# Recurrence of the next group spread over this group's stages, 14 of its 32 units ahead of the expert stage

### What is the reference?

```python
dt = softplus(dt_low @ W_dt.T + b_dt);  A = -exp(A_log)
def step(h, inp):                       # over the 128 tokens
    dA  = exp(dt_t[..., None] * A)
    dBx = dt_t[..., None] * B_t[:, None, :] * x_t[..., None]
    h = dA * h + dBx
    y = einsum('bdn,bn->bd', h, C_t)
    return (h, y)
y = ys + xconv * Dp
x = _layernorm(x + (y * silu(z)) @ W_out.T)
x = _layernorm(x + xattn0(x, ctx)); x = _layernorm(x + experts(x))
x = _layernorm(x + attn1(x));       x = _layernorm(x + xattn1(x, ctx))
x = _layernorm(x + ffn(x))
```

### What does the change do?

Units are counted half by half (all 16 states of the first, then of the second), and a `slot` holds what each engine does for one unit. The chains of attention steps become `s1`, `x1` and the next group's `x0` in one. Slots -1 to 13 of the group after next stand at steps 45 to 53 of the chain, two a step at its end, slots 14 to 28 among the experts, and slots 29 to 36 at steps 0 to 14 of the next chain, followed there by output projection and normalisation (`TAIL`), the projections of the group after next (`PRE_BODY`) and the feed-forward layer (`FFN`). B is spread once per unit; the input is written in place in PSUM, and the decays lie in SBUF. Banks of PSUM are given out anew.

```diff
-NS, NP, NT = 3, 4, 2
-ND, NM, NCS = 3, 3, 4
+NS, NP = 2, 4
+NE, NO = 3, 2
+NX, NDA, NH, NHC, NCS = 2, 4, 4, 5, 4
+CHAINS = {FIRST: [("x0", 0)], BODY: [("s1", 0), ("x1", 0), ("x0", 1)], NO_PRE: ..., LAST: [("s1", 0), ("x1", 0)]}
+EARLY = {-1: 45, 0: 46, 1: 47, 2: 48, 3: 48, 4: 49, 5: 49, 6: 50, 7: 50, 8: 51, 9: 51, 10: 52, 11: 52, 12: 53, 13: 53}
+MOE_SLOT = len(EARLY) - 1
+MOE_END = MOE_SLOT + 15
+CHAIN_SLOTS = dict(zip(range(MOE_END, LAST_SLOT + 1), (0, 2, 4, 6, 8, 10, 12, 14)))
+TAIL = dict(gate=15, out=(16, 17), add=18, stats=19, var=20, seed=21, newton=22, norm=(23, 24), turn=25, copy=26)
+PRE_BODY = dict(conv=(18, 19, 20, 21, 22, 23, 24, 25), z0=27, silu=28, low=29, bc=30, dt=(31, 32), ...)
+FFN = dict(hidden=(38, 39, 40, 41), relu=(39, 40, 41, 42), out=43, add=44, seed=45, norm=47)
...
-        S = [ps[:, i, :] for i in (4, 5, 0)]
-        P = ps[:, 1, :]
-        PTS = [PT, MS]
-        O = [ps[:, 2, :], ps[:, 3, :]]
-        MY = ps[:, 2:4, :]
-        DECAYS = [ps[:, i, :] for i in (4, 5, 0)]
-        MBB = ps[:, 6, :]
+        S = [ps[:, i, :] for i in (0, 1)]
+        PT, P, O = (ps[:, i, :] for i in (2, 3, 4))
+        R, MY = [ps[:, i, :] for i in (5, 6)], ps[:, 7, :]
...
 @block.tensor
+            def spread_b(g, i):
+                if i == 0:
+                    pe.wait_ge(m_bc, g + 1)
+                    pe.wait_ge(m_abs, g * 2 + 2)
+                if i >= NX:
+                    pe.wait_ge(m_h, g * UNITS + i - NX + 1)
+                n = i % STATE
+                nc.tensor.matmul(R[i % NX], sel[:, n:n + 1].to_broadcast([PARTS * 2 * STATE, 128]), bc[:, :],
+                                 start=True, stop=True).then_inc(m_bb, 1)
+            def add_y(g, i):
+                pe.wait_ge(m_hc, g * UNITS + i + 1)
+                nc.tensor.matmul(MY, ident, hc[i % NHC][:, :], start=False,
+                                 stop=(i % STATE == STATE - 1)).then_inc(m_y, 1)
+            def slot(g, i, before=None):
+                if i + 1 < UNITS:
+                    spread_b(g, i + 1)
...
                 def transposes(k):
                     after_step(pe, chain, g, "e", k)
-                    if k >= NT:
-                        after_step(pe, chain, g, "pt", k - NT)
+                    if k >= 1:
+                        after_step(pe, chain, g, "pt", k - 1)
...
                 def values(i):
-                    if i >= 2:
-                        after_seq(pe, chain, g, "r", i - 2)
+                    if i >= 1:
+                        after_seq(pe, chain, g, "r", i - 1)
...
                     if k + NS - 1 < steps:
                         scores(k + NS - 1)
+                    i = slot_at(k, kind)
+                    if i is not None:
+                        slot(g + 1, i)
+                    for i in early_slots(k, kind):
+                        slot(1 if kind == FIRST else g + 2, i)
                     if k < steps:
                         transposes(k)
...
+            for i in range(-1, LAST_SLOT + 1):
+                slot(0, i)
+            attention(FIRST, 0)
+            with pe.Fori(0, GROUPS - 2) as g:
+                experts(g, BODY)
+                attention(BODY, g)
+            experts(GROUPS - 2, NO_PRE)
+            attention(NO_PRE, GROUPS - 2)
+            experts(GROUPS - 1, LAST)
+            attention(LAST, GROUPS - 1)
...
 @block.scalar, decay: written to d_a in SBUF
+                nc.scalar.activation(d_a[i % NDA][:, :, 1:], dt[:, j, :].rearrange("p (s t) -> p s t", s=SG)[:, :, 1:], ACT.Exp,
+                                     scale=neg_a[:, j * STATE + n:j * STATE + n + 1]).then_inc(m_da, 1)
...
 @block.vector
+            def slot(g, i):
+                if i == STATE + 3:
+                    gated(g, 0)
+                if 0 <= i < UNITS:
+                    scan(g, i)
+                if i + 1 < UNITS:
+                    input_of(g, i + 1)
```

More of the change, by code:

```diff
@@ L274, in to_project, with last_projected, last_turned, end_of @@
         def to_project(k, chain):
[L276 to L282, removed]
+            i = PROJECT.get(k)
+            return i if i is not None and i < SG * len(chain) else None
+        def last_projected(k, chain):
+            return max([0] + [i for at_k, i in PROJECT.items() if at_k < k and i < SG * len(chain)])
+        def last_turned(k, chain):
+            done = [i for i in range(SG * len(chain)) if i * QUADS + TURN_X <= k]
+            return done[-1] if done else None
         def km_count(chain, g, i, half):
-            first = int(i < SG and chain[0] != "x0")
-            return g * (2 * SG - first) + 2 * (i % SG) + half + 1 - first
+            a, off = chain[i // SG]
+            first = int(a == "s1")
+            return (g + off) * (2 * SG - first) + 2 * (i % SG) + half + 1 - first
         def pair_count(g, p):
             return g * PAIRS + p + 1
+        def end_of(chain):
+            return STEPS * len(chain) + TURN_X - QUADS
+        def slot_at(k, kind):
+            if kind in (BODY, NO_PRE):
+                for i, at_k in CHAIN_SLOTS.items():
+                    if at_k == k:
+                        return i
+            return None
+        def early_slots(k, kind):
+            shift = {BODY: 0, FIRST: 2 * STEPS}.get(kind)
+            return [i for i, at_k in EARLY.items() if shift is not None and at_k == k + shift]
+        def pre_of(kind):
+            return {FIRST: PRE_FIRST, BODY: PRE_BODY}.get(kind)
+        def ffn_of(kind):
+            return {BODY: FFN, NO_PRE: FFN, LAST: FFN_LAST}.get(kind)
+        def last_step(kind):
+            f = ffn_of(kind)
+            return max(end_of(CHAINS[kind]), f["norm"] if f else 0)
         block = ctx.enter_context(nc.Block())
@@ L319, in _ @@
             store_c(0)
[L320 to L336, removed]
+            eng.wait_ge(m_z, 2)
+            eng.dma_start(x_pad[:, :, :], x_pad_d[1]).then_inc(x_pad_in, 16)
+            fetch_c(0, range(UNITS))
+            store_c(1)
+            fetch_c(1, range(0, early))
+            with eng.Fori(0, GROUPS - 2) as g:
+                period(g, BODY)
+            period(GROUPS - 2, NO_PRE)
+            period(GROUPS - 1, LAST)
         @block.tensor
@@ L356, in conv, with project_z @@
                 if k == TAPS - 1:
[L357 to L362, removed]
+                    mm.then_inc(m_xc, 1)
+            def project_z(g, j):
+                if j == 1:
+                    pe.wait_ge(m_silu, g * 4 + 1)
+                nc.tensor.matmul(MZ[j], W("w_z")[:, j * 128:(j + 1) * 128], x_pad[:, :, TAPS - 1:TAPS - 1 + LEN],
+                                 start=True, stop=True).then_inc(m_z, 1)
             def project_dt_low(g):
@@ new lines, in mamba_out @@
+            def mamba_out(g, p):
+                w_out = W("w_out").rearrange("p (j r) -> p j r", j=HALVES)
+                if p == 0:
+                    pe.wait_ge(m_yz, g * 2 + 2)
+                for s in range(p * PAIR, (p + 1) * PAIR):
+                    for j in range(HALVES):
+                        mm = nc.tensor.matmul(tiles(MOUT)[:, s, :], yz[:, j, s * 128:(s + 1) * 128], w_out[:, j, :],
+                                              start=(j == 0), stop=(j == HALVES - 1))
+                mm.then_inc(proj[0], 1)
@@ new lines, in mamba_turn, with tail @@
+            def mamba_turn(g):
+                pe.wait_ge(x_ready[0], g * SG + SG)
+                for s in range(SG):
+                    mm = nc.tensor.transpose(MTURNED[:, s * 128:(s + 1) * 128], xs[1][:, s, :], ident)
+                mm.then_inc(xT_ps[0], 1)
+            def tail(g, k):
+                for p in range(PAIRS):
+                    if k == TAIL["out"][p]:
+                        mamba_out(g, p)
+                if k == TAIL["turn"]:
+                    mamba_turn(g)
+            def ffn_hidden(g, f):
+                if f == 0:
+                    pe.wait_ge(xT_ready[4], g * SG + SG)
+                if f >= 2:
+                    pe.wait_ge(q_fp8, g * FFN_TILES + f - 1)
+                nc.tensor.matmul(FHID[f % 2], W("ffn_w1")[:, f * 128:(f + 1) * 128], xT[4][:, :],
@@ L555, in attention @@
-                for p in range(1, PAIRS):
-                    turn_pair(before, g, p)
+                if kind != FIRST:
+                    turn_pair(2, g, 0)
+                project(0, -1)
+                if kind != FIRST:
+                    turn_pair(2, g, 1)
                 for k in range(NS - 1):
                     scores(k)
-                for k in range(steps + TURN_X - QUADS + 1):
-                    for delay, work in ((TURN_R, transpose_r), (PROJECT_O, out_proj), (TURN_X, transpose_seq)):
-                        i = due(k, delay, chain)
-                        if i is not None:
-                            work(i)
+                for k in range(last_step(kind) + 1):
+                    i = due(k, TURN_R, chain)
+                    if i is not None:
+                        transpose_r(i)
+                    i = due(k, PROJECT_O, chain)
```

(283 more changed lines are left out.)

689 lines of the change are left out of this document (334 added, 355 removed).

### Where does the old version spend its time?

The page is one execution under the profiler, slowest core; times in us unless marked ns, Lnnn a source line. Parts: engine busy times, 40 slices in busy tenths (PEclk is TensorE's granted clock), DMA queues, the critical chain, the costliest instruction groups (busy, mean ns, idle before and its releaser), DMA issues.

```text
span 995.5 us, 15973 instructions
## 1 busy us (share of the span) xinstructions
PE 808.8 (81%) x4408; PEld 444.4 (45%) x4408; DVE 724.9 (73%) x1714; ACT 518.0 (52%) x2194; POOL 373.0 (37%) x263
## 2 busy tenths in 40 slices
PE   6665999799676699799776689979977769779975
PEld 2222555466332365456433345546632336455642
DVE  1998565589899474578999847458889966666781
ACT  3532664488542284378743156528864317327861
POOL 1475404333275231354165521324417534134410
PEclk9699899699998699899988879969999869889995
DMA  5221000001021000000112100000102100000000
GB/s 206 75 80 32 7 2 2 1 1 49 22 75 46 21 2 2 1 1 1 49 54 64 33 13 1 2 1 1 41 13 75 48 11 2 1 1 1 1 2 11
DMA packets 12175, 26.15 MB, mean 26 GB/s; under 512 B 1520, under 2 KB 1904, under 8 KB 11952
## 3 DMA queue, kind: packets, MB, share of 16 engines
q1 hardware_dynamic: 12080, 25.04, 7.8%
HBM read 23.86 MB, written 1.18 MB: 25 GB/s over the span
## 4 chain that ended last, share of the span: by engine, by line
PE 51%; DVE 28%; issue 13%; ACT 4%; POOL 2%; DVEq 1%; ACTq 0%; POOLq 0%
PE ps L500 13%; DVE h L996 10%; PE ps L511 6%; DVE d_bx L988 5%; PE ps L524 4%; PE ps L592 3%; PE ps L354 2%; PE ps L629 2%; PE ps L423 2%; PE ps L420 2%; PE ps L483 2%; ACT prob L792 2%; DVE prob_T L1063 2%; PE ps L422 1%; PE ps L540 1%
## 5 line engine op out<-in xcount | busy, mean ns | idle before, releaser
L792 ACT ACTIVATE prob<-ps,n_max 128x120 f32<-128x120 f32 (+1 forms) x768 | 268.9, 387 | 28.7 <-DVE n_max L1055 28.7
L1256 POOL TENSOR_TENSOR k_exp<-k_T,const_w 128x960 f32<-128x960 f32 (+1 forms) x92 | 169.9, 1867 | 263.0 <-ACT k_T L744 187.1
L500 PE MATMUL ps<-k_exp,q_T 128*128 128x480 f32 (+1 forms) x384 | 212.0, 638 | 15.7 <-ACT q_T L752 8.7
L1245 POOL TENSOR_TENSOR hc<-h,c_s 128x512 f32<-128x512 f32 x124 | 157.2, 1270 | 168.1 <-DVE h L996 167.5
L1055 DVE TENSOR_REDUCE n_max<-ps 128x4 f32<-128x480 f32 (+1 forms) x192 | 127.8, 665 | 99.1 <-PE ps L500 97.4
L792 ACT ACTIVATION_READ_ACCUMULATOR prob<-ps,n_max 128x1 f32 x768 | 176.9, 230 | 0.0
L730 ACT ACTIVATE ps<-dt,neg_a 128x508 f32<-128x508 f32 x128 | 87.7, 687 | 138.1 <-DVE h L996 137.4
L996 DVE TENSOR_TENSOR_SCAN h<-ps,d_bx 128x512 f32<-128x512 f32 x128 | 154.4, 1214 | 0.0
L432 PE MATMUL ps<-hc,const_w 128*128 128x512 f32 x248 | 133.8, 663 | 13.2 <-POOL hc L1245 13.1
L511 PEld LDWEIGHTS ps<-const_w,prob 128*120 128x120 f32 (+1 forms) x768 | 90.0, 140 | 115.5 <-ACT prob L792 66.4
L1063 DVE COPY prob_T<-ps 120x512 f32<-120x512 f32 (+1 forms) x192 | 130.8, 681 | 10.0 <-PE ps L524 4.8
(11 more groups left out here) (140 smaller groups left out, 1045.2 us busy)
## 6 DMA issues: line engine op xcount, KB each, us to landing
c_s<-c_rows SPq DMA_DIRECT2D x64, 256.0 KB, 3.2
rest_w<-rest_w_dram SPq DMA_DIRECT2D x1, 2888.0 KB, 11.5
x_pad<-x_pad_dram SPq DMA_DIRECT2D x4, 262.0 KB, 3.1
x<-x_tok_dram SPq DMA_DIRECT2D x4, 256.0 KB, 2.7
out_dram<-x SPq DMA_DIRECT2D x4, 256.0 KB, 2.1
mamba_w<-mamba_w_dram SPq DMA_DIRECT2D x1, 818.0 KB, 4.6
u<-conv_rep_dram SPq DMA_DIRECT2D x1, 512.0 KB, 5.5
ctx_T<-ctx_T_dram SPq DMA_DIRECT2D x4, 120.0 KB, 2.5
```

The lines of the kernel that those rows point to most:

```text
L500: nc.tensor.matmul(S[k % NS][:, 0:HQ * keys], q_T[:, s * LEN:(s + 1) * LEN], k_exp[s % 2][:, q * HQ:(q + 1) * HQ, 0:keys], start=True, sto ...
L792: ex = nc.scalar.activation(prob[k % NP][:, h_, 0:keys], S[k % NS][:, h_ * keys:(h_ + 1) * keys], ACT.Exp, bias=n_max[k % NP][:, h_:h_ + 1 ...
L1245: nc.gpsimd.tensor_tensor(hc[i % (2 * NM)][:, :], h[n % NM][:, j, :], c_s[n % NCS][:, :], ALU.mult).then_inc(m_hc, 1)
L1256: nc.gpsimd.tensor_tensor(*masked_k(s, half, 2, ATTN[a]["keys"]), ALU.mult).then_inc(at[a, "km"], 1)
```

### How long did it take before?

| | kernel before |
|---|---|
| median of 3 runs | 995.25 us |
| profiled execution, own time / span | 997.29 / 995.5 us |
| TensorE matmul busy | 808.8 us (81%) |
| VectorE busy | 724.9 us (73%) |
| ScalarE busy | 518.0 us (52%) |
| GpSimd busy | 373.0 us (37%) |
| mean granted TensorE clock | 0.894 |

### Faster or slower?

The kernel now needs 36.7% more time.

The changed kernel took 1,360.07 us (1,352.46 to 1,370.48, 4 runs) against 995.36 us for the kernel before: a ratio of 1.3667, 95% interval 1.3559 to 1.3776. That is 365 us more, outside the predicted range and on the other side of it.

The account below looks back on a forecast made before the run. The prediction took TensorE to bound the whole period: 206 us of work at 92% gives 224 us against 238, 14 us less, three times over 42 us, so 995 - 42 = 953; likeliest 955 us, range 918 to 995.

Parts of the forecast that it names:

- TensorE idles beside the scans and VectorE beside attention: Loop period before the change: VectorE busy 63.5 of 70 us in recurrence, TensorE 45.0 of 48 us in attention.
- overlapping them would give 42 us: Recurrence stages of groups 1 to 3, laid over attention and experts: three times 14 us saved, 995 to 953 us.
- 14 us were forecast: One period of the loop: 224 us against 238, so 14 us less.
- 206 were forecast: TensorE's work per period: 198.2 us plus 8.0 us added for spreading B and summing the last product.
- the 92% that the prediction divided by: TensorE's busy share in the attention stages, taken for the whole period: 206 / 0.92 = 224 us.
- the way to a slower kernel: Attention steps with fewer PSUM banks: wait for the copy exposed in most of 192 steps, 1,018 us; slower given 0.13.
- the previous step's copy of 0.68 us: Attention steps: with one transposed-probability bank, each transposition must wait for this copy on the previous step.
- half a copy each would be 65 us: Exposed copy wait in most of the 192 attention steps: 65 us, eating up the gain, for 1,018 us.
- score matmuls would cover most of it: Attention steps: most of the copy wait was taken as covered by score matmuls and recurrence slots; likeliest time 955 us.

### Why was the prediction wrong?

**The cause of the outcome.** The kernel is 365 us slower because two cuts of PSUM banks, three to two for scores and two to one for transposed probabilities, together with VectorE's order (maxima of step k+1, then copy of step k-1), put scores, maxima, copy and transposition of nearly every attention step in series, as a closed ring of waits. The transpositions waited for the copy 178 times, 250.3 us, and the maxima for the scores 182 times, 520.8 us. Putting that copy ahead of the maxima, and nothing else, brought the changed kernel from 1,360.07 to 1,092.3 us. The two cuts alone, in the kernel before, without any spreading, made it 1,472.67 us (one run); the score bank alone 1,173.73 and the transposed bank alone 1,023.73 us.

**What was right.** The prediction held that TensorE idles beside the scans and VectorE beside attention, and that overlapping them would give 42 us. With banks and order held alike, all the rest of the change gives 51 us in the swapped order and 113 us in the old one (there against a single run). In the swapped order a turn of the loop is 21 us shorter with the change than without it (258.5 against 279.8 us), where 14 us were forecast. TensorE's work in that turn is 211 us, where 206 were forecast, but this is 82% of the turn and not the 92% that the prediction divided by. The expert stage took up 15 units in 50 us against 32.6, VectorE busy for 47.7. So the gain is there, hidden by the larger loss; that its total of 51 us lies so near 42 is in part luck.

**The step that failed** is the one that let the banks cost nothing. The prediction named their loss as the way to a slower kernel, but said that the transposition would wait for "the previous step's copy of 0.68 us", that half a copy each would be 65 us, and that score matmuls would cover most of it. It priced the wait by the duration of the instruction waited for. What counts is what stands ahead of that instruction in its queue: the copy follows the maxima, the maxima need the scores, and with two score banks these are issued behind the previous transposition. Nothing was left to cover the wait, as the covering scores were a link of the ring. One turn of the ring, with no other work in it, was 2.97 us (0.61 + 0.82 + 0.47 + 1.07); with other matmuls in TensorE's queue and with scores of up to 1.9 us the steps were 4.3 us in the median, against 2.1 us in the kernel before. TensorE was busy 236 of the 329 us of a turn of the loop, 72% and not 92%. The 32 steps and feed-forward layer of the last stage took 178.7 us in place of 100.5, with no recurrence unit among them. The first chain of 48 steps with units took 279 us, against 209 with copy and maxima swapped.

**A second term left out: the score bank itself.** Without any ring, two score banks cost 179 us in the kernel before, because the maxima and exponentials of a step no longer have a step of time to hide in: the transpositions waited 77.8 us for the exponentials there, against 5.7 us. The prediction named the cut from three to two but had no term for it. Even in the swapped order, the kernel before goes from 1,037.74 us with all banks to 1,143.71 with fewer, 106 us, and this is more than the spreading gives. So the swapped changed kernel stays at 1,092.3, 97 us over the kernel before. From 994.11 us, that is 44 for the order, 106 for the banks and 51 back for the rest of the change. The division is along this one path; that the terms are the same in another order was not shown, and the second output bank, also dropped, was not priced alone.

**A third: the clock.** The prediction divided TensorE's work by a share of the time, as if its duration were fixed. In the last stage the granted clock was 0.65 against 0.84 before. In two neighbouring steps the same score matmuls took 1.91 us at a granted clock of 0.50 and 1.02 us at 1.00; the ring's turn with scores of 1.91 us is 4.27 us. TensorE's busy time rose from 808.8 to 970.9 us, by 162 us. The 72 added matmuls are about 32 us of this: 64 spreads of B are 28 us (55.7 against 27.6), and 8 sums over states are 4 us at 0.54 us each. The rest, about 130 us, lies on matmuls that both kernels have. Most of it came with the waits: with the copy put ahead of the maxima, and not a matmul fewer, TensorE's busy time fell from 970.9 to 861.3 us, and the granted clock of the last stage rose from 0.65 to 0.87. The Trainium skill, "TensorE: Matmul & The Clock Gate", part 1, says that the throttled state is the default and that activity releases it, with 1.2 GHz when idle and 2.4 GHz when busy. The trace agrees, with granted clocks of 0.50 and 1.00 and durations near two to one. How much of the 365 us would be left at a full clock was not tried.

### What carries over to other kernels?

A buffer count is a slack between queues. Before one is cut, go once round: from the producer's wait to the release, then to everything ahead of the release in the releasing engine's queue, and on until a free wait or the start is reached. If it comes back to the start, no step can be shorter than the sum of the ring's durations, whatever the busy shares say, and whatever else stands in those queues comes on top. Cuts do not add: here 179 and 29 us alone made 478 together, this last from one run. In a profile the sign of a ring is a pair of engines that wait for each other once in nearly every step, while the busy shares of both fall (here TensorE's from 81 to 71%, VectorE's from 73 to 54%); the remedy may be as small as the order of two instructions. And a gain by overlap should be weighed against the price of the space that it takes, measured on the old schedule first.

### What did the runs show of the hardware?

The granted clock changed between two neighbouring steps of the ring: 0.50 beside scores of 1.91 us that started at 1,209.14 us, and 1.00 beside scores of 1.02 us that started at 1,212.99 us. A loss of overlap was thereby made larger: TensorE's busy time grew by 162 us for some 32 us of added work, and 110 of the 162 went away when one copy was put ahead of the maxima in VectorE's queue.
